# Residual and token variance from once-turned centred tokens, attention's mean by one product, skip term and centred x before the last accumulations

### What does this kernel compute?

```python
x = x + tanh(g_xattn[0]) * scan_attention(ctx_1024, layernorm(x), ...)   # y + D*x, times silu(z)
x = x + tanh(g_ffn[0]) * quantized_ffn(layernorm(x), ...)
x = x + tanh(g_xattn[1]) * cross_attention(layernorm(x), ctx_1024, ...)  # q = ln(x @ Wq + bq), ..., ctx @ Wo + bo
x = x + tanh(g_ffn[1]) * moe(layernorm(x), ...)

# moe, X: tokens x 256
scores = sigmoid(X @ gate_w.T)
_, idx = top_k(scores + router_bias, 2)
gate = scores at idx, divided by their sum
h1, h3 = X @ W1, X @ W3                  # each expert
out = sum over experts of gate * ((silu(h1) * h3) @ W2)
out = out + (silu(X @ sw1) * (X @ sw3)) @ sw2
```

### What was edited?

The last step no longer gathers the residual and the attention's output in `YOUT`. `bT` is turned once, by two products with the identity, into the bank `HTB[0]`. ScalarE squares that with a running sum along the row, which gives the variance by token, and later adds to it the mean of each token (`xres`); VectorE adds `xres` to `YOUT` at the end in the place of a copy. The mean that the centring took away is made of two parts: that of `x2`, by a product of one column (`x2m`), and that of the attention, by VectorE's sum of `ctx` weighted with the row sums of Wo (`cw`, four operations) and one product of one column (`am`). The fifth group's products wait for `xmean`, as they write the bank that `am` is in; before they waited for the router's tanh. In the scan's part, the skip term `ud` and both halves of the centred x go to TensorE together ahead of the last three accumulations, for which the banks of `X1C` change places with `VB` and `DN`. The centred bias of q (`bqr`) moves from the scan to the end of the feed-forward, the small operations of the gate of z on GpSimd to a later place in the scan, and `xn` is made in two halves.

```diff
...
         x2 = sb("x2", [P, K2, P])
-        x2b = sb("x2b", [P, K2, P])
         x2s = sb("x2s", [P, K2, P])
...
         bT = sb("bT", [P, K2, P])
-        sq3 = later(K2 * P).rearrange("p (k c) -> p k c", k=K2)
+        sq3 = later(D)
+        xres = later(D)
+        ssum = sb("ssum", [P, 1])
+        xm = sb("xm", [P, 1])
+        xmean = sb("xmean", [P, 1])
+        cw = sb("cw", [P, P])
         lv = sb("lv", [P, 1])
...
         KB, KC, KW = 6, 5, 7
-        X1C = 1, 3
+        X1C = 0, 4
         VAR1 = 2
-        VB = 0, 4
-        GU = 2, 6, 1, 3, 7, 5
-        DN = 0, 4
-        X2C = 1, 3
+        VB = 1, 3
+        GU = 2, 6, 0, 4, 7, 5
+        DN = 1, 3
+        X2C = 0, 4
+        XM, AM = 1, 3
         QB, VAR2, QV, VBB = 5, 2, 6, 7
...
         WOB = 2, 3
-        LG, YOUT = 3, 2
+        YOUT = 2
         GB = 4, 5, 6, 7, 3
...
                 g.wait_ge(sem["gbv"], 2)
-                for k in range(K2):
-                    g.tensor_scalar(x2b[:, k, :], x2[:, k, :], gbv[:, k:k + 1], None, ALU.add).then_inc(sem["x2b"], 1)
...
             def gate_of_z():
-                yield T["scan"] + 0.9
+                yield T["scan"] + T["d"] * 2.5 + 1
                 g.wait_ge(sem["pool_const"], 1)
...
+                a.wait_ge(sem["bq_ps"], 1)
+                a.activation(bqr[:, :], ps[:, VBB, 0:D], ACT.Copy, scale=1.0 / P).then_inc(sem["bqr"], 1)
                 squared(X2C, sq2, "sq2", "x2c", "x2s")
...
-                for k in range(K2):
-                    a.wait_ge(sem["bT"], k + 1)
-                    a.activation(sq3[:, k, :], bT[:, k, :], ACT.Square).then_inc(sem["sq3"], 1)
+                a.wait_ge(sem["bTt"], 1)
+                a.activation(sq3, ps[:, HTB[0], 0:D], ACT.Square, accum_out=ssum[:, :]).then_inc(sem["sq3"], 1)
                 a.wait_ge(sem["r_half"], 1)
...
                     a.activation(mth[:, g % NG, :], ps[:, GB[g % NG], h1_at(g):h1_at(g) + INTER], ACT.Silu, scale=r3[:, :]).then_inc(sem["m_silu"], 1)
+                    if g == NG - 1:
+                        a.wait_ge(sem["xmean"], 1)
+                        a.activation(xres, ps[:, HTB[0], 0:D], ACT.Identity, bias=xmean[:, :]).then_inc(sem["xres"], 1)
                     for i, (c0, c1) in enumerate(BATCHES):
...
                 yield at(9.7)
-                a.wait_ge(sem["bqr"], 1)
+                a.wait_ge(sem["dbu0"], 2)
                 magnitude(2)
...
             def keys():
-                yield T["scan"] + T["d"] * 7.1
-                a.wait_ge(sem["bq_ps"], 1)
-                a.activation(bqr[:, :], ps[:, KC, 0:D], ACT.Copy, scale=1.0 / P).then_inc(sem["bqr"], 1)
                 yield T["scan"] + T["d"] * 13.4
...
                 v.wait_ge(sem["x1c"], 2)
-                v.tensor_tensor(xn[:, :, :], ps[:, X1C[0]:X1C[1] + 1:2, 0:P], rr[:, :].rearrange("p (a c) -> p a c", a=1).to_broadcast([P, K2, P]), ALU.mult).then_inc(sem["xn"], 1)
+                for k in range(K2):
+                    v.tensor_tensor(xn[:, k, :], ps[:, X1C[k], 0:P], rr[:, :], ALU.mult).then_inc(sem["xn"], 1)
                 v.wait_ge(sem["krstd"], 1)
...
                 copied(X2C, x2s, "x2s", "x2c", "sq2")
+                v.wait_ge(sem["x2m"], 1)
+                v.tensor_copy(xm[:, :], ps[:, XM, 0:1]).then_inc(sem["x2m"], 1)
                 loaded(v, "wo")
...
                 v.tensor_tensor(q2[:, 1, :, :], ps[:, RG, 0:2 * P].rearrange("p (a c) -> p a c", a=2), qpar[:, :, :], ALU.add).then_inc(sem["q2"], 1)
-                for s in range(SLOTS):
+                def summed(s):
+                    w = wos[:, s:s + 1]
+                    if s == 0:
+                        v.wait_ge(sem["ctx"], 1)
+                        i = v.tensor_scalar(cw[:, :], ctx[:, 0, :], w, None, ALU.mult)
+                    else:
+                        v.wait_ge(sem["cw"], s)
+                        i = v.scalar_tensor_tensor(cw[:, :], ctx[:, s, :], w, cw[:, :], ALU.mult, ALU.add)
+                    i.then_inc(sem["cw"], 1)
+                for s in range(3):
                     weighed(s)
+                summed(0)
+                weighed(3)
+                v.wait_ge(sem["ctx"], SLOTS)
+                summed(1)
                 for k in range(K2):
...
                     v.tensor_tensor(bT[:, k, :], ps[:, WOB[k], 0:P], x2sb[:, k, :], ALU.add).then_inc(sem["bT"], 1)
-                v.wait_ge(sem["var3"], 1)
-                v.tensor_scalar(lv[:, :], ps[:, LG, E:E + 1], LN_EPS, None, ALU.add).then_inc(sem["lv"], 1)
+                summed(2)
+                v.wait_ge(sem["sq3"], 1)
+                v.tensor_scalar(lv[:, :], ssum[:, :], 1.0 / D, LN_EPS, ALU.mult, ALU.add).then_inc(sem["lv"], 1)
+                summed(3)
                 v.wait_ge(sem["r3"], 1)
...
                 v.wait_ge(sem["gates"], 1)
+                v.wait_ge(sem["am"], 1)
+                v.scalar_tensor_tensor(xmean[:, :], ps[:, AM, 0:1], xm[:, :], negm[:, :], ALU.add, ALU.subtract).then_inc(sem["xmean"], 1)
                 for g in range(GROUPS):
...
                 v.wait_ge(sem["y2"], 1)
-                v.tensor_copy(xout[:, :], ps[:, YOUT, 0:D]).then_inc(sem["xo"], 1)
+                v.wait_ge(sem["xres"], 1)
+                v.tensor_tensor(xout[:, :], ps[:, YOUT, 0:D], xres, ALU.add).then_inc(sem["xo"], 1)
...
-                def x_centred(c):
-                    loaded(pe, "xo")
-                    pe.matmul(ps[:, X1C[c], 0:P], cA, xT[:, c, :], start=True, stop=False)
-                    pe.matmul(ps[:, X1C[c], 0:P], cNJ, xT[:, 1 - c, :], start=False, stop=False)
                 for n in range(1, NS + YLAG):
...
                         k = n - YLAG
-                        if k == NS - YLAG - 1:
+                        if k == NS - 3:
                             pe.wait_ge(sem["ud"], 2)
...
+                            loaded(pe, "xo")
+                            pe.wait_ge(sem["h"], NS - 2)
+                            for c in range(K2):
+                                pe.matmul(ps[:, X1C[c], 0:P], cA, xT[:, c, :], start=True, stop=False)
+                                pe.matmul(ps[:, X1C[c], 0:P], cNJ, xT[:, 1 - c, :], start=False, stop=False)
                         if k == NS - 1:
-                            x_centred(0)
                             pe.wait_ge(sem["p_last"], 1)
...
-                pe.wait_ge(sem["h"], NS)
-                x_centred(1)
                 centred(yo, X1C, "yz", "x1c", False)
...
                     for k in range(K2):
+                        pe.wait_ge(sem["xn"], k + 1)
                         for w in range(2):
...
                 pe.matmul(ps[:, VB[1], 0:D], kin[:, 2, :], wkvd[:, D:], start=True, stop=True).then_inc(sem["v_ps"], 1)
-                pe.wait_ge(sem["xn"], 1)
                 for m in range(MF):
...
+                for j in range(K2):
+                    mm = pe.matmul(ps[:, VBB, j * P:j * P + P], con[:, K_BQ + j:K_BQ + j + 1].to_broadcast([P, P]), cCM, start=True, stop=True)
+                mm.then_inc(sem["bq_ps"], 1)
                 centred(x2, X2C, "x2", "x2c", True)
+                for k in range(K2):
+                    mm = pe.matmul(ps[:, XM, 0:1], x2[:, k, :], con[:, K_J:K_J + 1], start=(k == 0), stop=(k == K2 - 1))
+                mm.then_inc(sem["x2m"], 1)
                 pe.wait_ge(sem["x2s"], 2)
...
-                def token_variance():
-                    pe.wait_ge(sem["sq3"], 2)
-                    for k in range(K2):
-                        mm = pe.matmul(ps[:, LG, E:E + 1], sq3[:, k, :], con[:, K_J:K_J + 1], start=(k == 0), stop=(k == K2 - 1))
-                    mm.then_inc(sem["var3"], 1)
-                def residual():
-                    pe.wait_ge(sem["x2b"], 2)
-                    for k in range(K2):
-                        pe.matmul(ps[:, YOUT, k * P:k * P + P], x2b[:, k, :], ident, start=(k == 0), stop=False)
-                def attended(s):
-                    pe.matmul(ps[:, YOUT, 0:D], ctx[:, s, :], wo[:, s, :], start=False, stop=False)
+                for k in range(K2):
+                    pe.wait_ge(sem["bT"], k + 1)
+                    mm = pe.matmul(ps[:, HTB[0], k * P:k * P + P], bT[:, k, :], ident, start=(k == 0), stop=(k == K2 - 1))
+                mm.then_inc(sem["bTt"], 1)
+                def attended():
+                    pe.wait_ge(sem["cw"], SLOTS)
+                    pe.matmul(ps[:, AM, 0:1], cw[:, :], con[:, K_J:K_J + 1], start=True, stop=True).then_inc(sem["am"], 1)
                 pe.wait_ge(sem["zeros"], 4)
...
                     pe.wait_ge(sem["hg"], min(GROUPS, -(-c1 * P // INTER)))
+                    if i == 0:
+                        pe.wait_ge(sem["xres"], 1)
                     if i >= 2:
...
                     for c in range(c0, c1):
-                        mm = pe.matmul(ps[:, YOUT, 0:D], hT[:, c, :], w2s[:, c, :], start=False, stop=(c == MM - 1))
+                        mm = pe.matmul(ps[:, YOUT, 0:D], hT[:, c, :], w2s[:, c, :], start=(c == 0), stop=(c == MM - 1))
```

(22 more changed lines are left out.)

### What does the profiler show before the change?

The page is one execution under the profiler, slowest core; times in us unless marked ns, Lnnn a source line. Parts: engine busy times, 40 slices in busy tenths (PEclk is TensorE's granted clock), DMA queues, the critical chain, the costliest instruction groups (busy, mean ns, idle before and its releaser), DMA issues.

```text
span 103.3 us, 1958 instructions; the slowest of 8 cores (101.6 to 103.3 us)
## 1 busy us (share of the span) xinstructions
PE 93.9 (91%) x728; PEld 78.1 (76%) x728; DVE 57.0 (55%) x112; ACT 60.1 (58%) x146; POOL 52.0 (50%) x70
## 2 busy tenths in 40 slices
PE   5979999899999999889998799777999999999990
PEld 4746968597999995668998699466996667767870
DVE  1008158996998899499942604891471484111101
ACT  1326949899999999839953237017864333214210
POOL 7100868999999559899999671930000200000000
PEclk9997699999999999999999999999999999999999
DMA  2989930489999999980000000000000000000001
GB/s 35 260 169 322 317 121 3 118 254 264 272 337 309 301 333 334 388 372 17 0 0 0 6 0 0 0 0 6 0 6 0 0 0 0 0 0 0 0 0 51
DMA packets 2936, 11.87 MB, mean 115 GB/s; under 512 B 344, under 2 KB 872, under 8 KB 2544
## 3 DMA queue, kind: packets, MB, share of 16 engines
q1 hardware_dynamic: 2624, 11.41, 35.7%
q10 hardware_dynamic: 304, 0.35, 1.1%
HBM read 11.62 MB, written 0.14 MB: 114 GB/s over the span
## 4 chain that ended last, share of the span: by engine, by line
PE 58%; ACT 22%; DVE 7%; DMA 7%; issue 2%; POOL 1%; ACTq 0%; DVEq 0%
PE ps L1174 12%; ACT dA L596 11%; DMA dtws<-in_dtw 7%; PE ps L1162 6%; PE ps L1018 5%; PE ps L1105 4%; DVE hb L761 3%; PE ps L1037 2%; ACT sp L637 2%; PE ps L1093 2%; DVE mxf L812 2%; PE ps L927 2%; PE ps L1007 2%; PE ps L1112 2%; PE ps L1145 2%
## 5 line engine op out<-in xcount | busy, mean ns | idle before, releaser
L761 DVE TENSOR_TENSOR_SCAN hb<-dA,ps 128x512 f32<-128x512 f32 x15 | 17.3, 1204 | 1.7 <-POOL pb L369 0.8
L992 PEld LDWEIGHTS ps<-diag,duT 128*128 128x128 f32 x96 | 12.2, 192 | 1.6 <-ACT duT L600 0.7
L596 ACT ACTIVATE dA<-dt_sb,negA 128x255 f32<-128x255 f32 x30 | 13.2, 504 | 0.2 <-DVE hb L761 0.2
L1174 PE MATMUL ps<-w13s,bT 128*128 128x352 f32 (+1 forms) x40 | 13.0, 464 | 0.3 <-DVE bT L833 0.3
L992 PE MATMUL ps<-diag,duT 128*128 128x128 f32 x96 | 12.4, 276 | 0.5 <-ACT duT L600 0.5
L369 POOL TENSOR_TENSOR pb<-hb,csb 128x256 f32<-128x256 f32 x15 | 10.7, 728 | 2.3 <-DVE hb L761 2.2
L1007 PE MATMUL ps<-pb,cst 128*128 128x256 f32 x32 | 9.7, 387 | 0.5 <-POOL pb L369 0.5
L333 POOL TENSOR_SCALAR mags<-mags 128x512 f32<-128x512 f32 x4 | 6.0, 1491 | 7.8 <-ACT mags L629 7.8
L1174 PEld LDWEIGHTS ps<-w13s,bT 128*128 128x128 f32 x40 | 7.2, 190 | 3.4 <-issue 0.4
L584 ACT ACTIVATE raw_gu<-ps,r 128x176 f32<-128x176 f32 x10 | 4.0, 407 | 8.2 <-PE ps L1174 8.2
L896 PE MATMUL ps<-zero 128*128 128x256 f32 (+1 forms) x20 | 6.5, 506 | 1.2 <-DVE zero L704 1.2
(11 more groups left out here) (227 smaller groups left out, 203.1 us busy)
## 6 DMA issues: line engine op xcount, KB each, us to landing
w13s<-in_w SPq DMA_DIRECT2D x2, 1764.0 KB, 19.1
w2s<-in_w SPq DMA_DIRECT2D x1, 1792.0 KB, 25.0
raw_gu<-in_w_gu SPq DMA_DIRECT2D x3, 512.0 KB, 8.7
raw_dn<-in_w_dn SPq DMA_DIRECT2D x1, 768.0 KB, 11.2
csb<-c_rows SPq DMA_DIRECT2D x1, 704.0 KB, 7.8
wo<-in_w_o SPq DMA_DIRECT2D x1, 512.0 KB, 11.4
con<-in_cons SPq DMA_DIRECT2D x1, 406.0 KB, 10.0
csb<-c_rows SPq DMA_DIRECT2D x1, 320.0 KB, 5.3
```

The lines of the kernel that those rows point to most:

```text
L596: a.activation(dA[:, n % 3, e, 1:L], dt_sb[:, e, 1:L], ACT.Exp, scale=negA[:, e, n:n + 1]).then_inc(sem["dA"], 1)
L761: v.tensor_tensor_scan(flat(hb[:, n % 3]), flat(dA[:, n % 3]), ps[:, input_bank(n), :], 0.0, ALU.mult, ALU.add).then_inc(sem["h"], 1)
L992: mm = pe.matmul(to, duT[:, t, e * P:e * P + P], diag[:, t, DIAG.index(n), :], start=True, stop=True)
L1174: mm = pe.matmul(ps[:, GB[g % NG], 0:w], bT[:, k, :], w13s[:, k, o:o + w], start=(k == 0), stop=(k == K2 - 1))
```

### What were the times without the change?

| | |
|---|---|
| device time, median of 3 runs | 105.03 us (104.73 to 105.2) |
| time of the profiled execution | 105.42 us |
| span of its slowest core (core 7) | 103.3 us |
| spans of the 8 cores | 101.6 to 103.3 us |
| PE busy | 93.9 us (91%) |
| ACT busy | 60.1 us (58%) |
| DVE busy | 57.0 us (55%) |
| POOL busy | 52.0 us (50%) |
| PE busy in the stretch 78 to 101 us | 22.47 of 23.00 us |
| ACT busy in the stretch 21 to 42 us | 20.29 of 21.00 us |

### Did it help?

Faster: a run takes 3.2% less time than it did.

The changed kernel takes 102.54 us, the median of four runs (101.39 to 103.5), where the kernel before takes 104.92 us (104.73 to 105.2). The ratio is 0.9681 with a 95% interval of 0.9637 to 0.9725, which is 3.3 us; the medians lie 2.4 us apart.

What follows compares the result with a forecast made beforehand. TensorE was taken to bound the kernel from the attention's end on, ScalarE the scan; 1.9 us (last step) + 0.4 (centred x) + 0.3 (bias copy) = 2.6 us gained, so 102.4 us, range 101.4 to 103.8.

Steps and rivals of the forecast that it cites:

- the last step: From the attention's end on: TensorE's list loses 2.50 us, gains 0.44 and 0.17, so 1.9 us less.
- the two causes that the prediction named for the scan: In the scan: centred x leaving the place ahead of the last accumulation, 0.4 us, and ScalarE losing the bias copy, 0.3.
- The turn: Behind the attention on TensorE: two products of centred tokens with the identity, of the residual's shape, adding 0.44 us.
- the wait at the fifth group: Behind the router: the fifth group now waits for the token mean; no wait over 0.2 us expected.
- The mean's column: Behind the attention on TensorE: one column for the attention's mean, half of the variance's 0.34 us, adding 0.17.
- The chain of timing: In the router: variance about 0.7 us earlier, gates near 83.6, mean near 83.85, when the fifth group is due.
- the earlier centred x: End of the scan: 0.44 us ahead of the last accumulation moves to where TensorE waits for products, gaining about 0.4.
- The bias copy: In the scan on ScalarE: the copy leaves, 0.27 us, entered in the sum as 0.3.
- The step that failed: In the scan: ScalarE bounds the scan itself, and loses the bias copy there, 0.27 us.
- the small operations on GpSimd: In the scan: coming later, they give slack to VectorE and nothing to ScalarE; no size in the sum.

### Why was the prediction right, and which terms were off?

The prediction was 102.4 us and the time is 102.54, inside the range of 101.4 to 103.8, and faster as forecast. By stages of the trace the gain is 2.6 us, the predicted sum, and that it meets the sum so closely is in part luck: the last step gave 1.77 us where 1.9 was predicted, the scan 0.74 where 0.7 was, but the two causes that the prediction named for the scan account for 0.47 us of it when put back one at a time.

**The main cause: TensorE's shorter list behind the attention.** Without a break TensorE set the end there, and the chain lost 2.50 us of variance, residual and attention products and gained 0.83. From the first centred tokens to the end it is 21.42 us instead of 23.19, so 1.77 us, against 1.9 predicted. With this part alone in the kernel before, the same stage is 21.42 us on all cores and the time is 103.07 us against 104.78. With everything but this part the stage is 23.20 us and the time 104.44. Over all runs, the cores whose mean granted clock was 0.99 or above have a median span of 101.6 us before, 99.8 with this part alone, 100.8 with the rest alone and 99.0 with both. So this part carries 1.8 of the 2.6 us.

**The turn cost what was predicted, though its row says more.** The prediction gave the turn of the tokens 0.44 us, as for the residual's product; it takes 0.71 in the chain, as it is now the first thing behind the wait for `bT`. The 0.27 us of start are not new: the first group carried them before (1.45 us for that group, 1.19 for the others) and no longer does. With the wait at the fifth group in place of that start, the first six groups take 7.47 us as against 7.48 before. The mean's column takes 0.12 instead of 0.17 us, and TensorE starts 0.10 us sooner behind `bT`. What brings the gain below 1.9 us is that wait, the term that the sum lacked. The Trainium skill, TensorE: Matmul & The Clock Gate, "Wait — 56ns, not 53.3ns?", gives back-to-back matmuls a spacing of columns through 2.4 GHz plus about 2.5 ns. FP8 and Floating Point Precision of the Trainium skill, "TensorE Precision Notes", says that true float32 goes through the array four times. By both, the attention's product of 256 columns would be an estimated 0.44 us; the trace agrees with 0.43 for one such float32 product.

**The wait at the fifth group was called at most 0.2 us and put into the sum at nothing; it is 0.31.** The fifth group now waits for the token mean behind the router. The chain of timing was foreseen well: variance 0.66 us earlier against the first centred tokens (0.7 predicted), gates 0.63 earlier. But the mean ends at 81.86 us on core 3, just when the group was due (80.65 + 1.19 = 81.84), and its weights were loaded only from 81.91. What was left out is that a group begins with a weight load, which in the trace waits for the same signal, 0.53 us idle, so that it did not run under the products of the group ahead.

**The end of the scan: 0.4 us predicted for the earlier centred x, 0.33 measured, and not by way of a free wait.** With skip term and centred x put back, the scan stage is 21.92 us instead of 21.59, and all of it arises behind the start of the last four scan instructions (6.63 us against 6.31). The prediction moved the centred x to where TensorE waits for products. It does leave the place between the last accumulations, but skip term and centred x, 1.31 us, now stand in the chain that ended last, in which TensorE has no break from 31.99 to 41.91 us.

**The bias copy: 0.3 us predicted, 0.14 measured.** The step that failed is that ScalarE alone bounds the scan up to `yo`. In the chain of the kernel before it does, up to the last scan instructions; in that of the changed kernel TensorE does from 31.99 us on, and GpSimd just ahead. With the copy put back, the last four scan instructions start 0.23 us later but the scan stage grows by 0.14 only, to 21.73 us: behind them TensorE's list ends last, with skip term, centred x and the last three accumulations in one piece. For the small operations on GpSimd nothing was predicted, and putting them back costs 0.06 us although VectorE then waits 1.26 us. Put back one at a time, the three parts cost 0.33 + 0.14 + 0.06 = 0.53 us; all of them together, and with them the old banks and the undivided `xn`, the stage is 22.33 us again, 0.74 over. The last 0.2 us was found in none of the three alone. Whether two of them hold it together, or the banks do, was not tried.

**What isn't in the sum.** The ratio stands for 3.3 us, the stages for 2.6. In the profile of the kernel before, six of eight cores run a piece of the attention at half clock and take 0.9 or 2.0 us more from `yo` to `bT` (34.8 or 35.9 us instead of 33.92); in that of the changed kernel no core does. Core 7, the slowest before, had lost 2.0 us so, which the prediction didn't weigh; core 5 has the same span of 103.3 us without it, as it began the scan only at 21.8 us. It is not the main cause: the kernel with the last step's part alone kept the frequent drops, in 19 of 32 core records, and still gained 1.7 us. How much of the 0.7 us between ratio and stages it holds is open.

### What carries over to other kernels?

Where the chain shows one engine without a break to the end, add up what leaves its list and subtract what enters; the start behind the wait (0.27 us here) moves to the new first instruction and leaves the old one, so count it once. A new wait stands at the product's weight load too, so a signal that comes just when the product is due is late (0.31 us here). Where a result is already there up to its mean, only the mean has to be added, and that needs one column: let idle engines reduce its inputs first. Here four float32 products of 256 columns (1.72 us) became one column of 0.12 us and four VectorE operations in its idle time, at the price of one turn (0.44 us). Where several engines are within some tenths of each other, undoing parts one by one can find less than undoing them together (0.53 against 0.74 us here).

### What did the runs show of the hardware?

A square with a running sum over 256 columns takes 0.38 us on ScalarE and is followed by an instruction of its own that reads the accumulator, 0.19 us; VectorE starts on the sum 0.50 us after the square's start (77.00 to 77.50).

TensorE's granted clock falls to half in the attention on some cores and not on others of the same run. Busy time by stretch of TensorE, kernel before, core 0 (stretch, us, PE busy, PEclk, DMA share, GB/s):

```profile
60.00:63.00 3.00, 2.74 (x31) 0.89 0.00 0
63.00:64.00 1.00, 1.00 (x12) 0.50 0.00 0
64.00:69.00 5.00, 4.53 (x48) 0.50 0.01 3
```

The same stretches of the changed kernel, core 0:

```profile
60.00:63.00 3.00, 2.86 (x31) 1.00 0.00 0
63.00:64.00 1.00, 0.88 (x16) 1.00 0.00 0
64.00:69.00 5.00, 3.35 (x56) 1.00 0.01 3
```

The second 16 products of the scores then take 2.09 us (from 62.65 us) instead of 1.15. 0.50 is 1.2 of 2.4 GHz. The Trainium skill, TensorE: Matmul & The Clock Gate, "What's actually happening", has these two levels alone, set by how busy the array has been; the trace agrees on the levels. Ahead of the fall TensorE had been busy for 2.99 of the 4.00 us from 53 to 57 and all of 57 to 60 us. Core 3 of the same run ran the same list with the same waits 1.3 us later (first scores at 61.98 us instead of 60.70) and kept the full clock. In the changed kernel, whose bias and mean products stand in the waits behind the feed-forward, TensorE was busy for 3.65 of the same 4.00 us and no core's clock fell there in the profiled run.

Counted over all runs, core records with a mean clock below 0.99 are 121 of 192 in the kernel before, 19 of 32 with the last step's part alone and 22 of 48 with the bias put back; with the bias behind the feed-forward they are 8 of 32 (the changed kernel), 25 of 80 (its scan's part alone), 11 of 32 (skip term and centred x put back) and 2 of 8 (gate of z put back). That is 60% (162 of 272) against 30% (46 of 152). The scan's part of the change goes with fewer falls, but putting the bias back restored only about half of the difference and left the median time where it was, so what causes the falls stays open.
